# Row scores and maxima thirteen pairs of tiles ahead of the key scores instead of sixteen

## The chip, the cores and the metric

The kernel runs on one core of a Trainium2 chip. The metric is the device time of one execution in microseconds (us), the median of several runs. The core has a matrix engine (TensorE, PE in the profile), a vector engine (VectorE, DVE), an activation engine (ScalarE, ACT), a general engine (GpSimd, POOL) and an engine that only issues transfers (SyncE, SP). Each works through its own list of instructions in order, and they meet at semaphores: an instruction list may stand at "wait until this semaphore has reached n".

## The reference, cut to what matters

One transformer block on `x` of shape (8, 512, 128): eight sequences of 512 tokens, 128 channels.

```
q, k, v = heads(layernorm(x) @ Wq.T + bq), ...     # 16 heads of 8 channels
attn = softmax(q @ k.T / sqrt(8)) * head_mask
x = x + (attn @ v) @ Wo.T + bo
x = x + moe(layernorm(x))      # shared expert + the 2 best of 8 experts, 128 -> 512 -> 128
```

## The kernel before, in words

The work has three parts. In the **opening** (to about 55 us) each of the 8 sequences is normalised, transposed and projected; q and k are each split into bf16 parts, stored to memory, and loaded again as operands of scores. In **attention** (about 55 to 414 us) softmax is computed with the maximum of each query row subtracted. In the **experts' part** (to the end) the rows have been scattered by expert and go through the feed-forward layers in tiles.

Attention goes over 8 sequences `b` and 4 groups of 4 heads `hg`; a group is numbered `g = 4b + hg`. For each group two kinds of scores are computed:

- **Row scores** (`row_scores`, L1344): 16 tiles of 128 queries by 512 keys, whose row maxima VectorE takes, two tiles (a **pair**) at a time (`row_max`, L956). So a group has 8 pairs.
- **Key scores** (`key_scores`, L1372): 16 tiles of 128 keys by 512 queries, one for each **step** s = 0 to 15. The maxima enter this product as two more rows of the query operand, so that ScalarE can take the exponential (`exps`, L817) straight from the bank and write `probs`.

Between the two the maxima of a group travel: GpSimd splits them into two bf16 parts (`max_split`, L485 and L487), TensorE transposes them (`max_rows`, L1397, called "mx"), ScalarE copies them out (`max_out`, L788), and SyncE loads them into the query operand with two small transfers (`load_shift`, L379). The first key score of a group waits for these (`s_sh`).

TensorE's list is written out by hand. In step s of group g it holds: the key score of step s; on every second step a pair of row scores of a later group; at s = MX_STEP (7) the mx of group g+1, which waits for GpSimd's split of group g+1; then half a key tile's product of probabilities and v (`pv`, L1387) in the steps that `PV_SLOTS` names; and a few extras for the sequence before (output projection at hg 1 step 2, transposes of the second layernorm's output at hg 2 step 11, router at hg 3 step 0, ranks at hg 3 step 13). Before the change the row scores in group g are those of group g+2, so rows run 16 pairs ahead of keys; the first 16 pairs are computed in the opening (`first_scores`, by `ROWS_EACH`, with the first mx behind pair `MX_AT`). Key scores use banks 7, 0 and 1 in turn; the row scores hold banks 2 to 5. In the last two groups, where no row scores are left, key scores also use banks 2 and 3 (`LATE_BANKS`); the first use of these waits until all maxima have been taken.

GpSimd's list in attention is `gather_and_route(b)`. It holds one split for each group, the gathers of v, and from b = 2 on eight indirect transfers (`route_step`, L611) that scatter the rows of sequence b-2 by expert. Each of these first waits for a number of exponentials of sequence b: `PUT_STEPS = (2, 5, 8, 11, 14, 17, 20, 23)`, that is, transfer n is issued once the exponential of step PUT_STEPS[n] is done, where 16 to 23 are steps 0 to 7 of hg 1. Behind them come the residual addition (L575), the scales of the second layernorm (`ln2_scales`, L536 to L550) and its application (`normalise_y`, L560).

VectorE's list takes one `row_max` for each pair, with short pieces of other work between.

Of the kernel before, what the change touches and what calls it, by code (L numbers as in the profile page):

```python
# [23 lines left out]
B, S, C = 8, 512, 128  # L24
H, D = 16, 8
J = 4
HG = H // J
P = 128
NT = S // P
# [11 lines left out]
NG = B * HG  # L41
K2 = 2
NC = NT * K2
# [13 lines left out]
def block_kernel(nc, x, WqT, WkT, WvT, WoT, bq, bk, bv, bo, head_mask, W1, b1, W2, b2, Wr, ident, iota8,  # L57
# [11 lines left out]
    with ctx:  # L69
# [165 lines left out]
        N_LD = 6  # L235
        ROWS_FROM, ROWS_EACH, MX_AT = 4, ((0, 1, 1), (1, 1, 2), (1, 1, 2), (1, 1, 2)), 10
        BK_X = 0
# [6 lines left out]

        MX_STEP = 7
        ROUTER_PAIRS = (1, 2, 3, 4, 5)
# [57 lines left out]
        for b in range(B):  # L304
            for hg in range(HG):
                for s in range(J * NT):
                    free = LATE_BANKS if b == B - 1 and hg >= HG - 2 else SCORE_BANKS
                    first_ones = [("mx", 0, 0)] if (b, hg, s) == (0, 0, 0) else []
                    for use in first_ones + [("key", b, hg, s)] + extras(b, hg, s):
                        bank = min(free, key=lambda k: held[k][0] if k in held else -1)  # L310
                        BANK[use], BEFORE[use] = bank, held[bank][1] if bank in held else None
                        held[bank] = (len(BANK), use)
# [157 lines left out]
        def _(pool):  # L470
# [80 lines left out]

            def normalise_y(b):

                pool.wait_ge(s_scale, b + 1)
                if b == 1:
                    pool.wait_ge(s_fill, 16)
                wait(pool, s_put, (b - 1) * (16 * NC))
                wait(pool, s_yTp, b - 1)
                for i in range(NT):
                    last = nc.gpsimd.tensor_scalar(y2s[b % 2][:, i, :, 0:C], x_sb[:, e_tile(b, i), :].unsqueeze(1).to_broadcast([P, K2, C]),  # L560
                                                   rstd[:, i:i + 1], neg_shift[:, i:i + 1], ALU.mult, ALU.add)
                last.then_inc(s_yn, 1)

# [88 lines left out]
            def gather_and_route(b):  # L652
                g, last = b * HG, b == B - 1
                max_split(g + 1)
                if b == 0:
                    prepare_tables()
                for n in range(NC):
                    if b == 0:
                        add_bias(n)
                    if n == NC // 2:  # L660
                        gather_v(b, 2)
                    if PUT_STEPS[n] > J * NT > PUT_STEPS[n - 1]:
                        max_split(g + 2)
                    if n == NC - 1 and b > 0:
                        residual(b - 1)
                    if b > 1:
                        route_step(b, n)
                gather_v(b, 3)
                max_split(g + 3)
                if b == 0:  # L670
                    fold_bias()
                if b > 0:
                    ln2_scales(b - 1)
                    normalise_y(b - 1)
                    y_row_ids(b - 1)
                if not last:
                    gather_v(b + 1, 0)
                    gather_v(b + 1, 1)
                    max_split(g + 4)
                if b > 0:  # L680
                    count_rows(b - 1)
                    find_slots(b - 1)
# [205 lines left out]
        def _(dve):  # L888
# [179 lines left out]
            for b in range(B):  # L1068
# [10 lines left out]
                first_max(b, 2 if len(first_rows(b, 1)) else 0)  # L1079
            for n in range(sum(sum(each) for each in ROWS_EACH), 2 * PAIRS):  # L1080
                row_max(n // PAIRS, n % PAIRS, n // PAIRS)
# [10 lines left out]
            def attend(b):  # L1092
                first, last = isinstance(b, int) and b == 0, isinstance(b, int) and b == B - 1
                for hg in range(HG):
                    g = b * HG + hg
                    ahead = not last or hg < HG - 2
                    for p in range(PAIRS):
                        if ahead:
                            row_max(g + 2, p, hg)
                        if 3 <= p < 7 and hg == 2:  # L1100
                            out_norm(b, 0, p - 3)
                        elif 3 <= p < 7 and hg == 0 and not first:
                            out_norm(b - 1, 1, p - 3)
                        if not first:
                            if hg == 1 and p >= 6:
                                ln2_stats(b - 1, p - 6)
                            if hg == 3 and p in ROUTER_PAIRS:
                                router_step(b - 1, ROUTER_PAIRS.index(p))
# [192 lines left out]
        def _(pe):  # L1301
# [155 lines left out]
            for b in range(B):  # L1457
# [10 lines left out]
                for n in first_rows(b, 2 if len(first_rows(b, 1)) else 0):  # L1468
                    first_scores(n)
            for n in range(sum(sum(each) for each in ROWS_EACH), J * NT):  # L1470
                first_scores(n)
# [3 lines left out]
            def attend(b):  # L1475
                first, last_b = b == 0, b == B - 1
                for hg in range(HG):
                    for s in range(J * NT):
                        key_scores(b, hg, s)
                        for a in ROW_TILES[s % J]:  # L1480
                            if hg < HG - 2:
                                row_scores(b, hg + 2, s // J * J + a)
                            elif not last_b:
                                row_scores(b + 1, hg - 2, s // J * J + a)
                        for kind, *which in extras(b, hg, s):
# [174 lines left out]
```

## Time and profile before

| | |
|---|---|
| median of 3 runs | 619.14 us (618.2 to 620.69) |
| the profiled execution | 616.48 us, span of the profile 614.3 us |
| TensorE busy | 594.2 us (97% of the span) |
| VectorE busy | 497.7 us (81%) |
| ScalarE busy | 455.0 us (74%) |
| GpSimd busy | 278.9 us (45%) |
| mean granted clock of TensorE | 0.994 |

The profile gives for each engine its instructions in order of time, with start and length in us. "[0.77 <-ACT probs L817]" behind a row is the idle time of the engine before it and what ended it. Matrix products overlap each other, so a row with x8 whose length is 0.65 occupies the engine for less: the start of the next row tells. A transfer's row on GpSimd or SyncE is its issue, not its landing.

### The profile page before, as it was taken

How to read it: one execution, taken by the hardware profiler on the slowest of the kernel's cores; microseconds unless marked ns; L12 is line 12 of the kernel's file. 1: busy time of each engine (PE TensorE's matmuls, PEld its weight loads, DVE VectorE, ACT ScalarE, POOL GpSimd, SP SyncE). 2: the span in 40 equal slices, each digit the busy share in tenths (PEclk: the TensorE clock that was granted, in tenths of full speed). 3: DMA queues.
4: the chain of work that ended last, by engine and by line, in shares of the span. 5: the costliest groups of instructions: out<-in, count | busy, mean ns of one | idle time of the engine just before them, and what ended most of it. 6: DMA issues, size and time to landing. Idle time of an engine off the chain costs nothing.

```text
span 614.3 us, 21564 instructions
## 1 busy us (share of the span) xinstructions
PE 594.2 (97%) x8083; PEld 413.3 (67%) x8083; DVE 497.7 (81%) x1081; ACT 455.0 (74%) x968; POOL 278.9 (45%) x475
## 2 busy tenths in 40 slices
PE   5797999999999999999999999999999999999997
PEld 2443557555665665665665665556799999999966
DVE  7789999999999999999999999715657777777558
ACT  3984999888888888888888888894355566666551
POOL 5856620134434434534534525536835555555500
PEclk9898999999999999999999999999999999999999
DMA  6497774222222222312322312001322222222173
GB/s 174 136 296 256 228 209 126 57 65 56 84 59 59 84 55 59 89 49 61 85 54 59 97 42 59 20 3 36 91 53 71 69 69 69 70 67 73 44 271 149
DMA packets 43820, 57.63 MB, mean 94 GB/s; under 512 B 11114, under 2 KB 31466, under 8 KB 43738
## 3 DMA queue, kind: packets, MB, share of 16 engines
q1 hardware_dynamic: 39418, 47.59, 27.0%
q0 software_dynamic: 4320, 8.89, 4.4%
q8 instruction: 58, 0.95, 0.7%
q14 instruction: 24, 0.20, 0.1%
HBM read 35.76 MB, written 20.42 MB: 91 GB/s over the span
## 4 chain that ended last, share of the span: by engine, by line
PE 88%; ACT 3%; POOL 2%; DVE 2%; DMA 2%; issue 2%; SPq 1%; POOLq 0%; DVEq 0%; ACTq 0%
PE ps L1372 18%; PE ps L1344 18%; PE ps L1387 18%; PE ps L1581 10%; PE ps L1569 10%; PE ps L1530 3%; PE ps L1521 3%; PE ps L1406 1%; PE ps L1423 1%; PE ps L1559 1%; DMA x_sb<-in_x 1%; POOL slots L611 1%; PE ps L1326 1%; ACT xn L725 1%; ACT probs L817 1%
## 5 line engine op out<-in xcount | busy, mean ns | idle before, releaser
L956 DVE TENSOR_REDUCE mx<-ps 128x2 f32<-128x1024 f32 x256 | 307.3, 1213 | 26.0 <-PE ps L1344 19.4
L817 ACT ACTIVATE probs<-ps 128x512 f32<-128x512 f32 x512 | 298.1, 600 | 32.6 <-PE ps L1372 13.2
L1372 PE MATMUL ps<-q_op,k_op 128*32 128x512 bf16 x2048 | 206.5, 382 | 1.3 <-DVE mx L956 1.0
L1344 PE MATMUL ps<-k_op,q_op 96*32 96x512 bf16 x2048 | 162.2, 382 | 2.2 <-DVE mx L956 2.0
L1387 PE MATMUL ps<-probs,v_op 128*32 128x256 f32 x2048 | 160.3, 378 | 0.0
L871 ACT ACTIVATE probs<-ps,b_cur 128x128 f32<-128x128 f32 x284 | 80.8, 368 | 60.5 <-PE ps L1569 59.8
L703 POOL DMA_INDIRECT results<-rest,row_id x71 | 71.6, 1009 | 68.6 <-DVE rest L1226 50.1
L1344 PEld LDWEIGHTS ps<-k_op,q_op 96*32 96x32 bf16 x2048 | 63.5, 97 | 53.5 <-DVE mx L956 14.7
L1387 PEld LDWEIGHTS ps<-probs,v_op 128*32 128x32 f32 x2048 | 71.5, 109 | 38.8
L1372 PEld LDWEIGHTS ps<-q_op,k_op 128*32 128x32 bf16 x2048 | 65.2, 96 | 44.7 <-issue 2.5
L611 POOL DMA_INDIRECT slots<-route_sb,slot_u x64 | 63.5, 992 | 49.6 <-ACT probs L817 41.6
L1581 PE MATMUL ps<-k_op,probs 128*128 128x128 f32 x568 | 75.1, 275 | 0.0
L1569 PE MATMUL ps<-xn,qk 128*128 128x128 f32 x568 | 75.0, 275 | 0.0
L1569 PEld LDWEIGHTS ps<-xn,qk 128*128 128x128 f32 x568 | 69.1, 192 | 0.1
L1581 PEld LDWEIGHTS ps<-k_op,probs 128*128 128x128 f32 x568 | 69.0, 192 | 0.2
L485 POOL CAST mx_parts<-mx 128x16 bf16<-128x16 f32 x32 | 6.2, 195 | 91.1 <-DVE mx L956 91.1
L1219 DVE COPY xn<-ps 128x128 f32<-128x128 f32 x71 | 20.7, 291 | 29.0 <-PE ps L1559 28.8
L842 ACT ACTIVATE probs<-ps,b_sb 128x512 f32<-128x512 f32 x32 | 21.9, 686 | 24.4 <-PE ps L1521 22.0
L1530 PEld LDWEIGHTS ps<-w_sb,probs 128*128 128x128 f32 x256 | 29.7, 192 | 2.4 <-issue 2.4
L1214 DVE COPY k_op<-w_sb 128x512 f32 x71 | 30.5, 429 | 0.0
L1210 DVE COPY qk<-w_sb 128x512 f32 x71 | 29.7, 419 | 0.7 <-issue 0.7
L1530 PE MATMUL ps<-w_sb,probs 128*128 128x128 f32 x256 | 30.2, 276 | 0.0
(164 smaller groups left out, 553.1 us busy)
## 6 DMA issues: line engine op xcount, KB each, us to landing
q_op<-q_scr SPq DMA_DIRECT2D x96, 96.0 KB
k_op<-k_scr SPq DMA_DIRECT2D x96, 96.0 KB
w_sb<-in_W SPq DMA_DIRECT2D x18, 256.0 KB, 4.0
probs<-slots SPq DMA_DIRECT2D x71, 64.5 KB, 1.8
q_scr<-probs SPq DMA_DIRECT2D x8, 384.0 KB, 3.6
k_scr<-probs SPq DMA_DIRECT2D x8, 384.0 KB, 4.0
k_scr<-probs SPq DMA_DIRECT2D x8, 256.0 KB, 4.4
probs<-results SPq DMA_DIRECT2D x4, 512.0 KB, 6.3
```

Source lines behind the costliest of these rows:

```text
L611: nc.gpsimd.indirect_dma_start(slots, bass.IndirectOffsetOnAxis(slot_u[:, K2 * i + k:K2 * i + k + 1], 0), y2s[b % 2][:, i, k, :], None).th ...
L703: nc.gpsimd.indirect_dma_start(results, bass.IndirectOffsetOnAxis(row_id[:, v, h:h + 1], 0), r_tile[:, v, h, :], None).then_inc(s_res[v], 16)
L817: nc.scalar.activation(probs[:, i, j, :], ps[:, BANK["key", b, hg, s], :], ACT.Exp, scale=float(D) ** -0.5).then_inc(s_exp, 1)
L871: nc.scalar.activation(hid_tile[:, par, c, :], ps[:, BK_TU + 2 * par + c // 2, TR * (c % 2):TR * (c % 2 + 1)], ACT.Gelu_apprx_tanh, bias=b ...
L956: nc.vector.reduce_max(mx[:, slot % 2, 2 * p:2 * p + 2], ps[:, bank:bank + 2, :], AX.X).then_inc(s_max, 1)
L1214: nc.vector.tensor_copy(w2_cur[v], w2_sb[:, e, :, :]).then_inc(s_w2c, 1)
L1344: last = nc.tensor.matmul(ps[c, BK_A + a % 4, :], q_op[hg][0:SH, j, P * i + c.start:P * i + c.stop], k_op[hg][0:SH, j, :], start=True, sto ...
L1372: last = nc.tensor.matmul(ps[c, bank, :], k_op[hg][:, j, P * i + c.start:P * i + c.stop], q_op[hg][:, j, :], start=True, stop=True)
L1387: last = nc.tensor.matmul(ps[32 * j:32 * j + 32, BK_O, cols], v_op[:, hg, i, j, :], probs[:, i, j, cols], start=(hg % 2 == 0 and i == 0 an ...
L1530: last = nc.tensor.matmul(ps[:, DN0 + b % 2, C * i:C * (i + 1)], hid[:, b % 2, c, P * i:P * (i + 1)], w2_sb[:, E, c, :], start=(c == 0), s ...
L1569: last = nc.tensor.matmul(ps[:, BK_TU + 2 * par + c // 2, TR * (c % 2):TR * (c % 2 + 1)], w1_cur[:, v, P * c:P * (c + 1)], yT_tile[:, par, ...
L1581: last = nc.tensor.matmul(ps[:, BK_TD + par, C * h:C * (h + 1)], hid_tile[:, par, c, P * h:P * (h + 1)], w2_cur[v][:, c, :], start=(c == 0 ...
```

## The change

Rows run 13 pairs ahead of keys. The opening computes 13 pairs instead of 16, three fewer. In attention the row scores of group g are now the last three pairs of group g+1 and the first five of group g+2; row scores end inside group 30 of 0 to 31 instead of with group 29. The mx of group g+1 moves from step 7 to step 9 of group g. On GpSimd the splits move too, since the last maxima of group g+1 are now taken inside group g, and `normalise_y` is cut in two halves with a split between. The late banks are used in the last group only.

```diff
-        ROWS_FROM, ROWS_EACH, MX_AT = 4, ((0, 1, 1), (1, 1, 2), (1, 1, 2), (1, 1, 2)), 10
+        ROWS_FROM, ROWS_EACH, MX_AT = 4, ((0, 1, 1), (1, 1, 1), (1, 1, 1), (1, 1, 1)), 9
-        MX_STEP = 7
+        MX_STEP, FIRST_PAIRS = 9, 13
-                    free = LATE_BANKS if b == B - 1 and hg >= HG - 2 else SCORE_BANKS
+                    free = LATE_BANKS if b == B - 1 and hg == HG - 1 else SCORE_BANKS
...
-            def normalise_y(b):
+            def normalise_y(b, half):
...
-                for i in range(NT):
+                for i in range(NT // 2 * half, NT // 2 * (half + 1)):
...
             def gather_and_route(b):
                 g, last = b * HG, b == B - 1
-                max_split(g + 1)
                 if b == 0:
                     prepare_tables()
                 for n in range(NC):
                     if b == 0:
                         add_bias(n)
+                    if n == 3:
+                        max_split(g + 1)
                     if n == NC // 2:
                         gather_v(b, 2)
-                    if PUT_STEPS[n] > J * NT > PUT_STEPS[n - 1]:
-                        max_split(g + 2)
                     if n == NC - 1 and b > 0:
                         residual(b - 1)
                     if b > 1:
                         route_step(b, n)
                 gather_v(b, 3)
-                max_split(g + 3)
+                max_split(g + 2)
                 if b == 0:
+                    max_split(g + 3)
                     fold_bias()
-                if b > 0:
+                else:
                     ln2_scales(b - 1)
-                    normalise_y(b - 1)
+                    normalise_y(b - 1, 0)
+                    max_split(g + 3)
+                    normalise_y(b - 1, 1)
                     y_row_ids(b - 1)
...
@@ VectorE
-            for n in range(sum(sum(each) for each in ROWS_EACH), 2 * PAIRS):
+            for n in range(sum(sum(each) for each in ROWS_EACH), FIRST_PAIRS):
...
-                        if ahead:
-                            row_max(g + 2, p, hg)
+                        pair = g * PAIRS + FIRST_PAIRS + p
+                        if pair < NG * PAIRS:
+                            row_max(pair // PAIRS, pair % PAIRS, pair // PAIRS)
...
@@ TensorE
-            for n in range(sum(sum(each) for each in ROWS_EACH), J * NT):
+            for n in range(sum(sum(each) for each in ROWS_EACH), FIRST_PAIRS):
                 first_scores(n)
...
-                            if hg < HG - 2:
-                                row_scores(b, hg + 2, s // J * J + a)
-                            elif not last_b:
-                                row_scores(b + 1, hg - 2, s // J * J + a)
+                            tile = (b * HG + hg) * (J * NT) + 2 * FIRST_PAIRS + s // J * J + a
+                            if tile < NG * (J * NT):
+                                row_scores(tile // (HG * J * NT), tile // (J * NT) % HG, tile % (J * NT))
```

## Rows read from the trace of the kernel before

**Rows 1.** The page: the chain of work that ended last, by engine.

```profile
PE 88%; ACT 3%; POOL 2%; DVE 2%; DMA 2%; issue 2%; SPq 1%; POOLq 0%; DVEq 0%; ACTq 0%
```

**Rows 2.** Busy time by stretch: length, each engine, PEclk (granted clock), DMA share, GB/s.

```profile
52.50:57.00 4.50, 2.54 (x44) 0.73 (x36) 4.50 (x5) 1.90 (x5) 3.09 (x4) 0.99 0.23 77
...
56.50:60.50 4.00, 4.00 (x48) 1.68 (x44) 3.74 (x9) 2.32 (x5) 2.89 (x8) 0.57 0.91 306
...
157.10:202.70 45.60, 45.58 (x805) 27.61 (x803) 42.11 (x57) 39.46 (x73) 19.85 (x46) 1.00 0.25 67
...
396.00:412.60 16.60, 16.51 (x283) 8.97 (x286) 2.90 (x18) 15.98 (x35) 6.41 (x21) 1.00 0.01 3
```

**Rows 3.** Waits from 66 to 385 us: total, times, longest.

```profile
POOL slots L611 <- ACT probs L817: 39.3, 43, 2.1
...
PEld ps L1344 <- DVE mx L956: 7.4, 15, 0.5
```

**Rows 4.** TensorE in order of time, sequence 2, hg 0, from step 7.

```profile
148.95 0.22 PE L1397 MATMUL ps<-id_bf,mx_parts 128*32 128x128 bf16 x1
...
149.59 0.65 PE L1344 MATMUL ps<-k_op,q_op 96*32 96x512 bf16 x8
150.03 0.65 PE L1372 MATMUL ps<-q_op,k_op 128*32 128x512 bf16 x8
```

**Rows 5.** ScalarE there: the exponentials from step 8 on.

```profile
149.93 2.17 ACT L817 ACTIVATE probs<-ps 128x512 f32<-128x512 f32 x4
```

**Rows 6.** GpSimd: transfer n = 2, first and last of six sequences.

```profile
150.80 0.96 POOL L611 DMA_INDIRECT slots<-route_sb,slot_u  x1 [0.77 <-ACT probs L817]
...
378.97 0.96 POOL L611 DMA_INDIRECT slots<-route_sb,slot_u  x1 [1.07 <-ACT probs L817]
```

**Rows 7.** TensorE: step 9 of hg 1 in sequence 2; mx in sequence 7.

```profile
162.03 0.43 PE L1372 MATMUL ps<-q_op,k_op 128*32 128x512 bf16 x4
...
377.12 0.22 PE L1397 MATMUL ps<-id_bf,mx_parts 128*32 128x128 bf16 x1
```

**Rows 8.** GpSimd in hg 1 of sequence 2.

```profile
160.16 0.97 POOL L611 DMA_INDIRECT slots<-route_sb,slot_u  x1 [2.00 <-ACT probs L817]
...
162.61 0.99 POOL L611 DMA_INDIRECT slots<-route_sb,slot_u  x1 [0.17 <-ACT probs L817]
163.63 0.47 POOL L528 TENSOR_TENSOR v_op<-v_all,bv_sb 128x128 f32<-128x128 f32 x1
```

**Rows 9.** GpSimd in hg 2 of sequence 2: the second layernorm applied.

```profile
171.64 2.17 POOL L560 TENSOR_SCALAR route_sb<-x_sb,rstd,neg_shift 128x256 f32<-128x256 f32 x4
```

**Rows 10.** TensorE there: the key scores of steps 9 and 10.

```profile
172.43 0.70 PE L1372 MATMUL ps<-q_op,k_op 128*32 128x512 bf16 x8
```

**Rows 11.** All engines, end of the opening and the first group.

```profile
48.45 0.19 POOL L485 CAST mx_parts<-mx 128x16 bf16<-128x16 f32 x1
...
49.08 0.22 PE L1397 MATMUL ps<-id_bf,mx_parts 128*32 128x128 bf16 x1 [1.17 <-POOL mx_parts L487]
49.23 1.13 PE L1326 MATMUL ps<-xnT,wk_sb 128*128 128x512 f32 x2
...
50.28 0.62 PE L1344 MATMUL ps<-k_op,q_op 96*32 96x512 bf16 x8
...
53.36 2.26 POOL L493 TENSOR_TENSOR probs<-rest,probs 128x512 bf16<-128x512 f32 x2 [4.43 <-ACT probs L742]
...
55.60 0.39 PE L1372 MATMUL ps<-q_op,k_op 128*32 128x512 bf16 x4
...
57.42 0.21 POOL L485 CAST mx_parts<-mx 128x16 bf16<-128x16 f32 x1 [0.97 <-DVE mx L956]
...
60.78 6.22 POOL L631 TENSOR_TENSOR x_sb<-x_sb,bo_sb 128x512 f32<-128x512 f32 x5
...
62.47 0.61 PE L1372 MATMUL ps<-q_op,k_op 128*32 128x512 bf16 x8
```

**Rows 12.** TensorE: first key scores of group 30.

```profile
395.98 0.61 PE L1372 MATMUL ps<-q_op,k_op 128*32 128x512 bf16 x8 [0.99 <-DVE mx L956]
```

More of the change, by code:

```diff
@@ L550, in ln2_scales @@
                 nc.gpsimd.tensor_tensor(neg_shift[:, :], neg_mean[:, :], rstd[:, some], ALU.mult).then_inc(s_scale, 1)
-            def normalise_y(b):
[L554 to L558, printed above, removed]
-                for i in range(NT):
+            def normalise_y(b, half):
+                if half == 0:
+                    pool.wait_ge(s_scale, b + 1)
+                    if b == 1:
+                        pool.wait_ge(s_fill, 16)
+                    wait(pool, s_put, (b - 1) * (16 * NC))
+                    wait(pool, s_yTp, b - 1)
+                for i in range(NT // 2 * half, NT // 2 * (half + 1)):
                     last = nc.gpsimd.tensor_scalar(y2s[b % 2][:, i, :, 0:C], x_sb[:, e_tile(b, i), :].unsqueeze(1).to_broadcast([P, K2, C]),
                                                    rstd[:, i:i + 1], neg_shift[:, i:i + 1], ALU.mult, ALU.add)
-                last.then_inc(s_yn, 1)
+                if half == 1:
+                    last.then_inc(s_yn, 1)
             def y_row_ids(b):
@@ L1095, in attend @@
                     g = b * HG + hg
-                    ahead = not last or hg < HG - 2
                     for p in range(PAIRS):
-                        if ahead:
-                            row_max(g + 2, p, hg)
+                        pair = g * PAIRS + FIRST_PAIRS + p
+                        if pair < NG * PAIRS:
+                            row_max(pair // PAIRS, pair % PAIRS, pair // PAIRS)
                         if 3 <= p < 7 and hg == 2:
```

## The prediction

> **What bounds the kernel now.** I read the page first: the chain that ended last is 88% TensorE [rows 1]. Then the busy time by stretch: in a middle sequence, 45.60 us long, TensorE is busy 45.58 us, VectorE 42.11, ScalarE 39.46 and GpSimd 19.85 [rows 2]. TensorE has no slack there, so its work costs full price, and so does anything it waits for. Then the waits from 66 to 385 us: GpSimd stands 39.3 us behind exponentials, 43 times, before a scatter transfer, and the row scores wait 15 times for a maximum [rows 3]. Last, the timelines around the mx. GpSimd has over half its time free, but its list is in order: what matters is not how much it does but behind which wait the split stands.
>
> **The change, part by part.** The work is the same: 256 pairs, 512 key scores, 32 splits. Only places change, so every term is a wait lost or made.
>
> *Two sizes used throughout.* From the start of a split (48.45) to its mx on TensorE (49.08) is 0.63 us [rows 11]. A pair of row scores occupies TensorE for 150.03 - 149.59 = 0.44 us, and a key score, half as many products of the same width, for 0.22 [rows 4]; the mx itself holds it for about 0.05 (the estimate is from its place beside a pv of which it delays the end).
>
> *hg 0 of sequences 2 to 7.* Before, the split of group g+1 was at the head of the list and over long before its mx. Now it stands behind transfer n = 2, which waits for the exponential of step 8, while the mx stands in step 9. In sequence 2 exponential 8 starts at 149.93 and transfer 2 at 150.80 [rows 5, 6]. With the mx and its copy gone from step 7 this comes about 0.15 earlier (an estimate, half of that copy's time and the mx's own): transfer at 150.65, over at 151.61, split, mx at 151.63 + 0.63 = 152.26. TensorE arrives after key score 9: 150.03 - 0.05 + 0.22 = 150.20 [rows 4]. It waits **2.06 us**. Nothing can be put in: behind the mx in TensorE's list stand key score 10, the row scores and pv, and ScalarE, with its three banks emptied, waits for those. The distance from mx to transfer 2 is 1.85 in sequence 2 (150.80 - 148.95) and in the last of the six (378.97 - 377.12) [rows 4, 6, 7], so it recurs six times.
>
> *hg 1 of sequences 2 to 7.* The split of group g+2 now stands behind the whole loop: transfer 6 (at 160.16, released by the exponential of step 4), the residual addition, transfer 7 at 162.61 and the gather of v, over at 163.63 + 0.47 = 164.10 [rows 8]. Then 0.03 + 0.63: mx at 164.76. TensorE is through key score 9 at 162.03 - 0.05 + 0.22 = 162.20 [rows 7]. It waits **2.56 us**, again six times. This chain starts from a step of the same group, so the wait in hg 0 does not use it up.
>
> *hg 2 of sequences 1 to 6.* The split of group g+3 stands behind the scales and the first half of the layernorm: 171.64 + 2.17 / 2 = 172.73, plus 0.02 + 0.63 = 173.38 [rows 9]; TensorE arrives at 172.43 - 0.05 + 0.22 = 172.60 [rows 10]. That is 0.78; the statistics ahead come some 0.08 earlier, so **0.7 us**. In sequence 7 ScalarE sets the pace by then and TensorE arrives later; I take nothing. In hg 3, and in hg 0 and 1 of sequences 0 and 1 apart from the first group, no transfer stands before the split and the third pair's maximum is taken around step 6: nothing.
>
> *Given back.* During a wait VectorE catches up. The 15 waits of row scores for a maximum [rows 3] are about 0.2 us each in TensorE's spacing; two a sequence fall behind the new wait of hg 0: **-0.4** for each of six sequences.
>
> *The opening and the first group.* Before the last v projection stand two pairs fewer, about 0.55 each (0.62 long at 50.28, less the overlap), and the k projection, 1.05 between 49.23 and 50.28, moves ahead of the mx into the 1.17 that TensorE waited for it [rows 11]. ScalarE copies v and then the maxima of group 0, and the loads of these release key score 0 (55.60): all come 1.1 + 1.05 = 2.15 earlier. But the split of group 1 moves from ahead of the tables to behind the tables and four bias additions. GpSimd's list from the third parts at 53.36 to the additions at 60.78 took 7.42, of which 0.97 was a wait for a maximum and about 0.45 the old split: 6.0 is left. Begun at 53.36 - 2.15 = 51.2 it is through at 57.2; four additions of 6.22 / 5 make 5.0, so 62.2; mx at 62.8. Key score 10 before: 62.47 + 0.22 = 62.69 [rows 11]. So by step 10 the gain of 2.15 is all spent, +0.1. The wait is 1 to 4 us long, and the stretch behind a thin one had a granted clock of 0.57 over 4.00 us, about 3.4 us of it at 1.2 instead of 2.4 GHz [rows 2]. Bounds: no such stretch more than before (0), or one more (+1.7). With a little for a late load of shift rows I take **+1.0** for the opening.
>
> *The end.* Before, group 30 began with a wait until all maxima were taken: 0.99 idle before the key score at 395.98 by the row, about 1.2 with the modelled end of the product before it [rows 12]. It goes, since group 30 keeps three banks. In its place three pairs, 3 x 0.44 = 1.3 us, come into the stretch from 396.00 to 412.60, where TensorE is busy 16.51 of 16.60 and ScalarE 15.98 [rows 2]. What it has to spare there lies between 0.09 and the whole 1.3, as the ends of products are modelled and ScalarE is nearly full too; I take 0.6. So 1.3 - 0.6 - 1.2 = **-0.5**; bounds -1.2 and +0.1.
>
> *Sum.* 1.0 + 6 x (2.06 + 2.56 - 0.4) + 6 x 0.7 - 0.5 = 1.0 + 25.3 + 4.2 - 0.5 = **+30.0 us**. Against the profiled execution's 616.48 that is 646.5; the median of the runs is 2.66 higher, 619.14, which gives 649.1. I put 648.
>
> Of the clock the rows show this: it fell to the lower level in the stretch from 56.50, after TensorE had been busy, in pieces, for 2.54 us of 4.50, and stayed at the upper one (1.00) behind the single wait of 1.0 us before 395.98 [rows 2, 12]. The Trainium skill (TensorE: Matmul & The Clock Gate, "HAM oscillation — how this bites in real kernels") tells of a kernel whose matrix engine waits once in each round of its loop and whose clock falls every time. The trace of before has no recurring wait, so no row shows it here; by that account the sum would be the first rival's, by the rows it stays as above.
>
> **The rivals.** *The clock falls behind the new waits (0.12).* For it: the stretch from 56.50 [rows 2]. Against: between the new waits TensorE works some 8 us without a gap, and a wait of 1.0 us brought no fall. A fall lasts about 3.4 us and costs half, 1.7; behind each of the 12 waits over 2 us that is 20 us: about 668; behind some of them, 655 to 665.
>
> *Half of it (0.12).* One of the two kinds of wait doesn't appear as read: GpSimd gets to the split of hg 0 or of hg 1 in time, or TensorE recovers a part from lags I count as fixed. For it: the gaps of VectorE and ScalarE behind TensorE are short and I read them from one sequence. Then about 13 to 16 us less: 633 to 636.
>
> *Faster (0.07).* TensorE isn't held at the mx, since it comes to step 9 no earlier than the split. It decides if the mx could run 2.6 us later than its place, two to four steps, without harm. Then only the ends count: -2.15 and -0.5, so 616.5. Against: the mx is in one list with what follows, and 150.20 is well before 152.26.
>
> *Nothing (0.03).* Small waits and the gains at the ends cancel: 617 to 622.
>
> *As summed (0.66):* 641 to 656 (bounds: opening -2.15 to +3, each wait by 0.3 us either way over 18 of them, end as above).
>
> **How the numbers follow.** The range leaves out faster and nothing (0.10) and the upper part of the clock's case (about 0.08), and takes in most of the half case: 634 to 658. A measurement of this kernel tells about 0.5%, 3 us, from no change. Slower by more: 0.66 + 0.12 + 0.12 = 0.90; within: 0.03; faster: 0.07.
>
> **What the profile after would show.** Right: TensorE's rows L1397 with idle before them that GpSimd's L487 ended, about 2 us in hg 0 and 2.5 us in hg 1 from sequence 2 on, 0.7 in hg 2, nothing in hg 3; sequences 2 to 6 of about 50.5 us instead of 45.6; sequence 1 of about 46.3; a first key score near 53.4 and a long wait at the first mx; no wait before group 30; ScalarE idle at key score 10. Wrong: if L1397 shows no idle, the reading of the lists is at fault; if the idle is there and sequences grow more than it, look at the granted clock behind it; if they grow less, the lag of VectorE and ScalarE was worth more than 0.4.

## The result and the profile after

The change makes the kernel slower: median 655.37 us (649.38 to 659.03, 10 runs) beside 618.33 us for the kernel before on the same chip (616.34 to 620.69, 10 runs). The ratio is 1.0591, 95% interval 1.0554 to 1.0627. The profiled execution took 659.26 us, with a span of 657.1; it is one of the slower ones, just above the ten timed: its mean granted clock is 0.974, that of the ten 0.977 to 0.987. Before it was 616.48 and 614.3.

The chain that ended last has less TensorE in it and more GpSimd; before, TensorE was 88% and GpSimd 2% [rows 1].

```profile
PE 72%; POOL 11%; issue 5%; DVE 4%; ACT 4%; DMA 3%; SPq 1%; POOLq 0%; ACTq 0%; DVEq 0%
```

GpSimd itself did no more than before: 278.2 us busy, 42% of the span. What TensorE waited for from 66 to 450 us (engine, line, what it waited for; total, times, longest):

```profile
PE ps L1401 <- POOL mx_parts L487: 26.6, 17, 2.2
...
PEld ps L1376 <- DMA q_op<-mxT: 4.4, 4, 2.8
...
PEld ps L1348 <- DVE mx L960: 0.9, 3, 0.4
```

L1401 is the mx, 1397 before; L1376 the key scores, L1348 the row scores. The wait of row scores for a maximum went from 7.4 us in 15 pieces [rows 3] to 0.9 in three. The mx rows on TensorE, in order of time; the bracket is TensorE's idle time and what ended it:

```profile
158.90 0.23 PE L1401 MATMUL ps<-id_bf,mx_parts 128*32 128x128 bf16 x1 [1.86 <-POOL mx_parts L487]
172.86 0.23 PE L1401 MATMUL ps<-id_bf,mx_parts 128*32 128x128 bf16 x1 [2.14 <-POOL mx_parts L487]
...
210.56 0.23 PE L1401 MATMUL ps<-id_bf,mx_parts 128*32 128x128 bf16 x1 [1.85 <-POOL mx_parts L487]
226.22 0.23 PE L1401 MATMUL ps<-id_bf,mx_parts 128*32 128x128 bf16 x1 [2.16 <-POOL mx_parts L487]
237.22 0.23 PE L1401 MATMUL ps<-id_bf,mx_parts 128*32 128x128 bf16 x1 [0.30 <-POOL mx_parts L487]
...
416.25 0.24 PE L1401 MATMUL ps<-id_bf,mx_parts 128*32 128x128 bf16 x1 [1.85 <-POOL mx_parts L487]
431.89 0.23 PE L1401 MATMUL ps<-id_bf,mx_parts 128*32 128x128 bf16 x1 [2.15 <-POOL mx_parts L487]
443.11 0.23 PE L1401 MATMUL ps<-id_bf,mx_parts 128*32 128x128 bf16 x1 [1.38 <-POOL mx_parts L487]
```

In all six sequences from 2 on, hg 0 waits 1.84 to 1.86 us and hg 1 2.14 to 2.16; hg 2 waits about 0.3 in sequences 3 to 6 and 1.38 in sequence 7; hg 3 never. GpSimd in hg 0 and in hg 1 of sequence 3 shows why (before, transfers at the same places: [rows 6, 8]):

```profile
209.04 0.96 POOL L613 DMA_INDIRECT slots<-route_sb,slot_u  x1 [1.01 <-ACT probs L821]
210.00 0.20 POOL L485 CAST mx_parts<-mx 128x16 bf16<-128x16 f32 x1
210.29 0.21 POOL L487 TENSOR_TENSOR mx_parts<-mx,mx_parts 128x16 bf16<-128x16 f32 x1
...
222.79 1.30 POOL L577 TENSOR_TENSOR x_sb<-x_sb,rest 128x512 f32<-128x512 f32 x1
224.26 0.98 POOL L613 DMA_INDIRECT slots<-route_sb,slot_u  x1 [0.17 <-ACT probs L821]
225.26 0.47 POOL L528 TENSOR_TENSOR v_op<-v_all,bv_sb 128x128 f32<-128x128 f32 x1
225.66 0.21 POOL L485 CAST mx_parts<-mx 128x16 bf16<-128x16 f32 x1
```

In hg 0 the split follows the transfer without a gap, in hg 1 the transfer and one addition for v: it was ready to go and had no turn. Two stretches of the new kernel, then, in the columns of [rows 2] (granted clock third from the end): one behind the wait at 172.86, and all of sequence 4 to 5, from one output projection to the next.

```profile
174.00:178.00 4.00, 4.00 (x51) 2.46 (x44) 2.25 (x2) 2.25 (x4) 0.00 (x0) 0.57 0.02 4
...
268.86:320.66 51.80, 47.48 (x807) 26.23 (x803) 42.48 (x57) 40.33 (x73) 19.70 (x47) 0.97 0.22 57
```

The granted clock fell behind five of the twelve waits of about 2 us: those at 172.86, 210.56, 276.39, 364.40 and 416.25. TensorE counts as fully busy in such a stretch, since its products take longer. Output projections follow each other in 48.3, 53.3, 50.2, 51.8, 51.9 and 51.9 us, where before it was 45.6. The first and the one of 50.2 hold no fall, that of 53.3 two, the others from sequence 4 on one each: a fall costs about 1.65.

The opening and the first sequence:

```profile
49.89 0.21 PE L1401 MATMUL ps<-id_bf,mx_parts 128*32 128x128 bf16 x1 [0.33 <-POOL mx_parts L487]
...
55.94 0.62 PE L1376 MATMUL ps<-q_op,k_op 128*32 128x512 bf16 x4 [2.25 <-DMA q_op<-mxT]
...
64.02 0.23 PE L1401 MATMUL ps<-id_bf,mx_parts 128*32 128x128 bf16 x1 [0.92 <-POOL mx_parts L487]
...
81.29 0.40 PE L1376 MATMUL ps<-q_op,k_op 128*32 128x512 bf16 x4 [2.27 <-DMA q_op<-mxT]
```

Key score 0 is not earlier than before (55.60, [rows 11]); it waits 2.25 for its shift rows. At 81.29, in hg 2 of sequence 0, a key score waits 2.27 for shift rows again. The chain there (start, length, what):

```profile
75.19 0.26 ACT mxT L792
75.45 0.02 issue
75.47 0.51 SPq L379
75.97 0.04 issue
76.02 5.23 DMA q_op<-mxT
81.25 0.04 issue
```

The second of two loads of 4 KB lands 5.2 us after its issue, behind the weights of the experts, while the transfer engines were busy for 0.80 to 1.03 of the time (76 to 82 us); half of the 64 such loads in this execution land within 1.8 us. The Trainium skill (DMA: Bandwidth & Descriptors, "Anatomy of one DMA — SWDGE (gpsimd) path") gives a fixed cost of about 2.0 us for a transfer that GpSimd issues. These are issued by SyncE; their median is near that figure, and this one took more than twice as long.

The opening itself ran slower here than it need have, and not by the change. Its granted clock was at the lower level from 16.98 for 6.8 us; before it was there for 3.4 us. Below is the stretch from 16 to 24 us in the change and in the kernel that loads the experts' weights in sequence 1 (it comes later in this document; its opening is the same, and its clock stayed up), in the columns of [rows 2]:

```profile
16.00:24.00 8.00, 6.14 (x18) 3.99 (x19) 4.63 (x19) 7.00 (x15) 5.72 (x6) 0.57 0.29 98
...
16.00:24.00 8.00, 5.23 (x28) 3.45 (x29) 4.88 (x20) 7.87 (x18) 5.72 (x6) 1.00 0.29 99
```

In that other execution the first mx came at 48.22 and key score 10 at 62.74; in the change at 49.89 and 64.03. So the rows of the opening above hold some 1.3 us that the change did not bring.

### The profile page after: what moved, and what is told of

Read it like the earlier page. It is cut to its first block, busy times and chain, and to the rows that moved or that the text cites. A ratio compares the mean times of both kernels' runs of the same rounds, so it can differ in the third digit from the quotient of the medians.

```text
span 657.1 us, 21564 instructions
## 1 busy us (share of the span) xinstructions
PE 608.2 (93%) x8083; PEld 413.5 (63%) x8083; DVE 504.9 (77%) x1081; ACT 460.1 (70%) x968; POOL 278.2 (42%) x475
## 4 chain that ended last, share of the span: by engine, by line
PE 72%; POOL 11%; issue 5%; DVE 4%; ACT 4%; DMA 3%; SPq 1%; POOLq 0%; ACTq 0%; DVEq 0%
PE ps L1391 14%; PE ps L1376 13%; PE ps L1348 12%; PE ps L1584 10%; PE ps L1572 10%; POOL slots L613 4%; PE ps L1533 3%; PE ps L1524 3%; ACT probs L821 2%; DMA q_op<-mxT 1%; PE ps L1410 1%; PE ps L1427 1%; PE ps L1562 1%; PE ps L1330 1%; DMA x_sb<-in_x 1%
## 5 line engine op out<-in xcount | busy, mean ns | idle before, releaser
L821 ACT ACTIVATE probs<-ps 128x512 f32<-128x512 f32 x512 | 301.8, 598 | 51.2 <-PE ps L1376 28.9
L1376 PE MATMUL ps<-q_op,k_op 128*32 128x512 bf16 x2048 | 212.0, 391 | 5.3 <-DMA q_op<-mxT 5.1
L1348 PE MATMUL ps<-k_op,q_op 96*32 96x512 bf16 x2048 | 164.9, 390 | 0.9 <-DVE mx L960 0.9
L1391 PE MATMUL ps<-probs,v_op 128*32 128x256 f32 x2048 | 163.8, 388 | 0.0
L1376 PEld LDWEIGHTS ps<-q_op,k_op 128*32 128x32 bf16 x2048 | 63.2, 97 | 54.2 <-issue 7.5
L1348 PEld LDWEIGHTS ps<-k_op,q_op 96*32 96x32 bf16 x2048 | 64.4, 99 | 49.9 <-issue 7.6
L1401 PE MATMUL ps<-id_bf,mx_parts 128*32 128x128 bf16 x32 | 7.2, 226 | 28.0 <-POOL mx_parts L487 27.8
```

Of the source, the lines that this page charges most:

```text
L821: nc.scalar.activation(probs[:, i, j, :], ps[:, BANK["key", b, hg, s], :], ACT.Exp, scale=float(D) ** -0.5).then_inc(s_exp, 1)
L1348: last = nc.tensor.matmul(ps[c, BK_A + a % 4, :], q_op[hg][0:SH, j, P * i + c.start:P * i + c.stop], k_op[hg][0:SH, j, :], start=True, sto ...
L1376: last = nc.tensor.matmul(ps[c, bank, :], k_op[hg][:, j, P * i + c.start:P * i + c.stop], q_op[hg][:, j, :], start=True, stop=True)
L1391: last = nc.tensor.matmul(ps[32 * j:32 * j + 32, BK_O, cols], v_op[:, hg, i, j, :], probs[:, i, j, cols], start=(hg % 2 == 0 and i == 0 an ...
```

## The experiments

Three groups: is it the order of GpSimd's list or the lead (the first four); what is each wait worth, alone (the next two); what do the opening and the ends do (the last five). Every ratio is to the kernel before on the same chip. Its median was 618.09 beside the first four, 618.11 beside the next four and 618.98 beside the last three. "Less than the change" compares with 655.37, measured on another chip, where the kernel before had 618.33. Each kernel was profiled in one execution.

### Lead of 13 pairs, splits moved forward

```diff
-                    if n == 3:
+                    if n == (1 if b == 0 else 2):
                         max_split(g + 1)
...
+                    if n == NC - 1:
+                        max_split(g + 2)
...
                 gather_v(b, 3)
-                max_split(g + 2)
...
+                    max_split(g + 3)
                     normalise_y(b - 1, 0)
-                    max_split(g + 3)
                     normalise_y(b - 1, 1)
```

> The change with its four splits moved forward in GpSimd's list: that of group g+1 before transfer 2 (in sequence 0 behind two additions of the bias instead of four), of g+2 before the residual addition, of g+3 before the layernorm. Lead of 13 pairs, mx at step 9. If the late splits are the cause: no mx waits over 0.4 us, sequences of 45.6 to 46 us, the mean clock back near 0.99, and, with the opening's 2.15 us kept and perhaps 2 to 3 us lost once to a late load of shift rows in sequence 0, 614 to 620 us, ratio to before 0.993 to 1.003. Rival, that the shorter lead itself or the mx at step 9 costs the time: the waits move to VectorE's maxima or to the shift rows and the time stays above 635.

Measured: 626.99 us, ratio 1.0109 (1.0073 to 1.0144). 28.4 us of the 37 are gone by the order of a list alone, and with them the waits of the mx. But it did not come down to the 614 to 620 expected. What is left (66 to 450 us):

```profile
PE ps L1377 <- DMA q_op<-mxT: 5.1, 5, 2.8
...
PE ps L1402 <- POOL mx_parts L487: 0.2, 1, 0.2
```

Key scores wait for shift rows, 2.79 us at 80.38, with a fall of the clock behind it, and 0.5 to 0.7 in four later groups. The two steps by which the mx was moved back were two steps of slack for the transfer.

### Lead of 16 pairs, splits late

The kernel before, with the changed `gather_and_route` and `normalise_y` and

```diff
-        MX_STEP = 7
+        MX_STEP = 9
```

> The kernel before, lead of 16 pairs, with only GpSimd's list of the change and the mx at step 9. If the late splits are the cause: waits of about 1.9 us in hg 0 and 2.1 in hg 1 of sequences 2 to 7 and 0.3 to 0.8 in hg 2, about 4.6 to 5 us a sequence, and some falls of the clock of 1.7 us each: 645 to 657 us. Rival, that it takes the shorter lead: 617 to 622 us.

Measured: 657.16 us, ratio 1.0616 (1.0543 to 1.0689): as slow as the change itself, with none of its shorter lead, and just above the 645 to 657 expected. The mx rows are the same, 1.85 in hg 0 and 2.14 or 2.15 in hg 1 (below one of sequence 3), and the wait ahead of group 30 [rows 12] is still there:

```profile
225.34 0.29 PE L1401 MATMUL ps<-id_bf,mx_parts 128*32 128x128 bf16 x1 [2.15 <-POOL mx_parts L487]
...
436.81 0.40 PE L1376 MATMUL ps<-q_op,k_op 128*32 128x512 bf16 x4 [0.98 <-DVE mx L960]
```

So the lead of 13 is not the cause; the late splits, which came with it, are. The kernel above shows that this lead does not need them.

### The mx at step 9, alone

> The kernel before with nothing but the mx at step 9 instead of 7. If the late splits are the cause this does next to nothing except that the shift rows land 1.3 us later relative to the next group: 618 to 622 us. Rival, that the later mx makes the key scores of each group wait for their shift rows: 31 groups by 0.5 us or more, above 634.

Measured: 625.53 us, ratio 1.0098 (1.0067 to 1.0129), more than expected.

```profile
82.04 0.40 PE L1372 MATMUL ps<-q_op,k_op 128*32 128x512 bf16 x4 [3.73 <-DMA q_op<-mxT]
```

This load takes 6.7 us behind the experts' weights, and the clock falls behind the wait, at 82 to 85. The other sequences have 45.9 to 47.1 us instead of 45.6; those without a wait for shift rows have 45.9, with no single wait to show for it. TensorE's small waits for exponentials grow from 1.0 us to 8.5 (weight loads of the key scores, 66 to 385 us). So the position of the mx, which the prediction costed at nothing, is worth 7.4 us by itself; some 5.4 of it is the wait at 82.04 and the fall behind it.

### Splits moved forward and the mx at step 8

The first kernel of this section with `MX_STEP = 8`.

> As the first of these, the mx at step 8. If what is left there is the late load of shift rows in sequence 0, it falls by 0.65 us or a little more, unless the split is not ready at step 8 and the mx waits some tenths in each group: 613 to 620 us.

Measured: 620.79 us, ratio 1.0040 (1.0014 to 1.0066), just above the 613 to 620 expected. The wait at 80.38 is down to 0.97 (at 78.34) and has no fall of the clock behind it. 0.4 us a sequence more than before stay, 46.07 instead of 45.63, as with the mx at step 9 alone.

### One wait at a time: hg 0

The changed kernel with one line:

```diff
-                    if n == 3:
+                    if n == (3 if b == 0 else 2):
                         max_split(g + 1)
```

> The changed kernel with one thing undone: in sequences 1 to 7 the split of group g+1 stands ahead of transfer n = 2 again, in place of behind it. Everything else of the change stays. This takes away the wait at the mx of hg 0 in six sequences (1.85 to 1.86 us each by the rows of the changed kernel, 11.1 together) and nothing else. My theory, that each wait costs its own length and where the granted clock fell behind it 1.7 us more: the clock fell behind 3 of the 6 waits of hg 0, so 11 to 16 us less than the changed kernel, 639 to 645. Rival, that one wait of a sequence is a regulator and the other grows when it goes (the lists only shift against each other): the waits at the mx of hg 1 grow from 2.15 to 3 or more and the time stays at 650 or above. Rival, that the waits lie beside other lags: less than 8 us less.

Measured: 642.28 us (641.46 to 645.24), ratio 1.0398 (1.0364 to 1.0433), 13.1 less than the change. The waits of hg 1 stay at 2.14 to 2.16; those of hg 0 are gone but one of 0.20. The waits don't regulate each other. Of the six left, three had a fall of the clock behind them. One with and one without:

```profile
167.00:172.00 5.00, 4.60 (x81) 2.92 (x81) 3.10 (x5) 3.39 (x7) 0.26 (x2) 1.00 0.08 20
...
216.00:222.00 6.00, 5.53 (x73) 3.47 (x77) 2.73 (x4) 2.91 (x6) 0.34 (x2) 0.72 0.04 12
```

### One wait at a time: hg 1

```diff
+                    if n == NC - 1:
+                        max_split(g + 2)
...
                 gather_v(b, 3)
-                max_split(g + 2)
```

> The changed kernel with another thing undone: the split of group g+2 stands ahead of the residual addition and transfer 7, in every sequence, in place of behind the whole loop and the gather of v. This takes away the wait at the mx of hg 1 in six sequences (2.14 to 2.16 us each, 12.9 together). My theory: with the falls of the clock behind some of them 13 to 18 us less than the changed kernel, 637 to 643. In sequence 1 nothing changes (no transfer there). A small wait may stay, since transfer 6 is still ahead of the split: under 0.4 us each. Rival, that the wait of hg 0 grows in exchange: its rows above 2.2 us, the time at 648 or above. Together with the kernel that undoes hg 0 the two savings should add up to the 28 to 32 us by which the kernel with all splits moved forward is faster than the changed one, less 2 to 4 for hg 2 and the first group.

Measured: 635.5 us (633.92 to 637.43), ratio 1.0285 (1.0256 to 1.0315), 19.9 less than the change and more than expected: the six waits of hg 0 stay at 1.85 each, and in the profiled execution the clock fell behind none of them.

```profile
110.00:430.00 320.00, 305.63 (x5346) 176.84 (x5342) 276.17 (x372) 268.52 (x486) 127.09 (x301) 1.00 0.21 57
```

The granted clock is 1.00 over all 320 us. In the changed kernel the same stretch has 0.97. So 12.9 us of the 19.9 are the waits of hg 1 as the rows count them, and the rest fits the falls that went, those behind hg 0 among them. The projections follow each other in 47.8 to 48.3: 45.6, the wait of 1.85, and 0.3 to 0.8, of which 0.2 is a part of the wait that the row leaves out (see below).

The two single repairs give 33.0 us together, where 24 to 30 was expected; the kernel with all splits moved forward gave 28.4. That one has its own wait of 2.79 for shift rows with a fall behind it, which the two here (1.42 and 1.56, no fall) don't have.

### The experts' weights in sequence 1

```diff
-                if hg == 0:
+                if b == 0:
...
-                for e in range(hg, NE, HG):
+                for e in range(hg, NE if b == 1 else 0, HG):
...
-                    if first:
-                        load_experts(hg)
-                        if hg == 1:
-                            fill_slots()
+                    if first and hg == 1:
+                        fill_slots()
+                    if (b == 0 and hg == 0) or b == 1:
+                        load_experts(b, hg)
```

> The changed kernel, but the 16 loads of the experts' weights are issued by SyncE in sequence 1 in place of sequence 0, in the same places of its list (two small biases stay in sequence 0). It tests one suspected cost: in sequence 0 the load of the shift rows for hg 2 took 5.2 us from issue to landing behind the weights, key score 0 waited 2.3 us, and the granted clock fell at 82 to 85. My theory: that wait and that fall go, 3.5 to 4 us less than the changed kernel up to the projection of sequence 0; sequence 1 may get a part of it back, as the weights now travel there beside its own loads (0 to 4 us). In all 651 to 655.5. Rival, that the landing is late for another reason (the operands of later groups in the same queue): the wait before key score 0 of hg 2 stays above 1.5 us.

Measured: 650.43 us (650.27 to 653.62), ratio 1.0540 (1.0509 to 1.0570), 4.9 less, a little more than expected. The wait at 81 and the fall behind it are gone, and sequence 1 has no wait for shift rows in exchange: the projection of sequence 0 comes at 111.56 instead of 117.07. Of these 5.5 us, 1.3 were there at key score 10 already, from the clock in the opening. And 2.27 us is what the wait cost in one execution: where the weights stayed in sequence 0 and the code around the load is that of the change, it was 1.56 (hg 1 repaired), 1.42 (hg 0 repaired) and 0.50 (the own queue, below), without a fall. So how much of the 4.9 this wait explains is not shown. All twelve waits at the mx are as before; here the clock fell behind three, all in hg 0 (at 203.13, 254.98 and 357.03).

### The late banks, alone

The kernel before with `hg == HG - 1` in place of `hg >= HG - 2` for the late banks.

> The kernel before with one part of the change alone: the late banks are used in group 31 only, no longer in group 30. The lead stays at 16 pairs and all splits where they were. The wait of 0.99 (about 1.2 with the modelled end before it) until all maxima are taken goes from before group 30; in exchange group 30 has three banks in place of five. My theory: the wait goes and ScalarE, nearly full there (15.98 of 16.60 us), gives back a part or all of it as waits for banks: 616.5 to 618.5 where the kernel before has 618.1, the same by what can be measured. Rival, that three banks cost more than the wait: 619 or above, with TensorE waiting for exponentials in group 30.

Measured: 618.14 us, ratio 0.9996 (0.9976 to 1.0016): the same. The wait for all maxima before group 30 is gone; TensorE's only wait left there (390 to 420 us) is

```profile
PE ps L1397 <- ACT probs L817: 0.2, 1, 0.2
```

From the last output projection (386.30) to the first transposes behind the last group (423.99) it takes 37.69 us, before 385.21 to 423.31, 38.10. So 0.4 of the 1.2 us is a gain, too little to be seen in the time; the rest is given back in that stretch, where group 30 has three banks for five (weight loads of key scores wait 2.4 us for exponentials, before 1.0). The projection itself is 1.09 later here, a difference that comes from ahead of it and is no part of this edit: a key score at 78.53 waited 1.34 for its shift rows, with the code of the kernel before.

### The first shift rows in a queue of their own

```diff
                 if b == B - 1:
                     max_out(0, 0)
+                    act.wait_ge(s_mxT, 1)
+                    for a in range(SHIFTS):
+                        n = J * NT
+                        nc.scalar.dma_start(q_op[0][SH + a:SH + a + 1, :, :].rearrange("o j (n t) -> o (j n) t", t=P),
+                                            mxT[n * a:n * (a + 1), 0, :]).then_inc(s_sh[0], 16)
```

and SyncE's `load_shift(0, 0)` taken out.

> The changed kernel, but the two loads of the first group's shift rows are issued by ScalarE, in a queue of their own, right behind its copy of the maxima, in place of by SyncE behind the stores of the parts. It tests why the opening gained nothing. In every kernel so far key score 0 came at 55.3 to 56.0, however early the maxima were copied (in two of them TensorE waited 3.2 and 3.7 us for it). My theory: the loads stand in SyncE's queue behind the stores issued before them, and land when those are through; in their own queue they take some 2 us, key score 0 comes at 53.5 to 54.5, and, since the split of group 1 still stands behind the tables and the additions, the first mx waits all the longer and step 10 is not earlier. In all 653 to 656. Rival, that the transfer engines are full whatever the queue: key score 0 stays at 55.3 or later.

Measured: 656.76 us (655.7 to 657.72), ratio 1.0605 (1.0580 to 1.0630): no gain.

```profile
50.07 0.25 ACT L790 ACTIVATE mxT<-ps 32x128 bf16<-32x128 f32 x1
50.35 1.25 ACTq L808 DMA_DIRECT2D q_op<-mxT  x2
...
54.64 0.62 PE L1379 MATMUL ps<-q_op,k_op 128*32 128x512 bf16 x4 [2.61 <-DMA q_op<-mxT]
...
63.73 0.23 PE L1404 MATMUL ps<-id_bf,mx_parts 128*32 128x128 bf16 x1 [2.62 <-POOL mx_parts L485]
```

The issue is over at 51.60 and the data there 3 us later, in its own queue too. Key score 0 is 1.3 us earlier than in the change, but only 0.6 earlier than in the kernel with the weights in sequence 1 (55.26), which has the same opening with the clock up. So a queue of its own helps little while the transfer engines are full. The mx waits 1.7 us longer than in the change, as expected, since the key scores ahead of it come earlier. Something that was not expected adds to it: the issue holds ScalarE for 1.3 us, so GpSimd gets the third parts, which stand ahead of the split in its list, 1.45 us later (this kernel, then the one with the weights in sequence 1):

```profile
52.35 2.26 POOL L491 TENSOR_TENSOR probs<-rest,probs 128x512 bf16<-128x512 f32 x2 [4.26 <-ACT probs L744]
...
50.90 2.26 POOL L493 TENSOR_TENSOR probs<-rest,probs 128x512 bf16<-128x512 f32 x2 [2.83 <-ACT probs L746]
```

With the weights in sequence 1 the first mx behind key score 0 came at 62.36, without a wait; here it came at 63.73.

### All repairs, and the kernel before with two of them

The fourth kernel with the weights in sequence 1 and ScalarE's queue for the first shift rows:

> A version meant to beat both: the lead of 13 pairs with all splits moved forward and the mx at step 8 (620.8 us so far), with the experts' weights loaded in sequence 1 and the first shift rows loaded by ScalarE in a queue of their own. From the 618.7 us of span: the wait for shift rows of 0.97 at 78 goes, and key score 0 comes 1.5 to 2 us earlier, with the split of group 1 no longer in its way: 617 to 619 us. The 0.44 us more for each sequence stay, so a clear win over the kernel before is not to be expected. Rival, that the opening's gain is lost again at the first mx: 620 or above.

Measured: 620.35 us, ratio 1.0031 (1.0011 to 1.0052): above the 617 to 619 expected and where the rival had it. The projection of sequence 0 comes at 111.18, 0.23 earlier than before, and 46.06 us a sequence eat that up. The best that was found for a lead of 13 pairs is 0.3% slower than the kernel before.

The kernel before with the late banks in group 31 only and ScalarE's queue:

> The kernel before with the late banks in group 31 only and the first shift rows loaded by ScalarE in a queue of their own. Here the maxima were copied at 52.6, the load landed at 55.5, but two pairs of row scores stood on TensorE up to 55.6 anyway, at the pace of VectorE. So by my theory the load is hidden and nothing changes: 617.5 to 618.5 where the kernel before has 618.1. Rival, that key score 0 waits for the load: 616 or 617.

Measured: 618.45 us, ratio 0.9987 (0.9966 to 1.0008): the same. None of these versions is measurably faster than the kernel before.

## Why the prediction was right or wrong

The forecast of a slower kernel held, and 655.37 lies in the range; but 37 us came where the sum said 30, and the range reached that far because it took in part of a rival, the falls of the clock, that the sum itself left out. The sum was made against one profiled execution, whose span grew by 42.8. The terms, span against span, waits as the rows give them:

| term | predicted | profile after |
|---|---|---|
| opening and sequence 0, to its projection | +1.0 | +5.7 (111.41 to 117.07) |
| six waits in hg 0 | 6 x 2.06 | 6 x 1.85 |
| six waits in hg 1 | 6 x 2.56 | 6 x 2.15 |
| hg 2 | 6 x 0.7, none in sequence 7 | 4 x 0.3, and 1.38 in sequence 7 |
| given back | -0.4 a sequence | +0.35 a sequence is left over |
| clock | none behind the waits at the mx | five falls of 1.65, 8.3 |
| end | -0.5 | +0.1 |

Summed: 5.7 + 11.1 + 12.9 + 2.6 + 2.1 + 8.3 + 0.1 = 42.8. The +0.35 is what the other terms leave over, and it depends on how a wait is counted; see below.

**The waits in hg 0 and hg 1** were read rightly, in place, cause and number, and by the two single repairs each is worth at least its length (13.1 us for 11.1, 19.9 for 12.9), the rest in keeping with falls of the clock that went. The rows show 0.2 to 0.4 less than the estimate. The row's idle time starts at the modelled end of the product before it, where the estimate started at its issue. From start to start, in sequence 4:

```profile
260.18 0.40 PE L1376 MATMUL ps<-q_op,k_op 128*32 128x512 bf16 x4
262.42 0.23 PE L1401 MATMUL ps<-id_bf,mx_parts 128*32 128x128 bf16 x1 [1.84 <-POOL mx_parts L487]
```

262.42 - 260.18 - 0.22 for the key score itself is 2.02, where 2.06 was forecast. In the same way hg 1 of sequence 3 is 226.22 - 223.67 - 0.22 = 2.33 (2.56 forecast), and hg 2 there 0.51 (0.7).

**Given back.** The 15 waits of row scores did go, as forecast, 7.4 us to 0.9. By the rows the sequence without a fall, 50.18, is 45.63 + 1.85 + 2.15 + 0.30 and 0.25 more, where 0.4 less was said. Counted from start to start it is 45.63 + 2.02 + 2.33 + 0.51 and 0.31 less, and the three sequences behind it, less a fall each, give the same 0.3. So in these four the forecast of 0.4 given back came near. In the first two 0.7 us more than the waits and falls came together, 0.55 of it a wait for shift rows at 127.39. The step that failed is another: that the new place of the mx costs nothing in itself. The kernel with all splits forward and the mx at step 8 has 46.07 a sequence with hardly a wait at the mx, and the mx at step 9 in the kernel before 45.9. How much of that the change itself pays beside its long waits can't be read from its rows. Where the 0.3 to 0.4 us arise within a sequence is open: the rows show many small waits for exponentials, and in the kernel with the mx at step 8 the chain of work from 157 to 203 us has VectorE's row maxima in it for 10.2%, where before it has none.

**The opening.** The step that failed is the last part of "all come 2.15 earlier". The maxima did come earlier: with the clock up in the opening they were copied 2.46 earlier (50.06 for 52.52, the kernel with the weights in sequence 1), in the change only 0.79 (51.73), with the clock at the lower level for 3.4 us more than before. Neither helped key score 0. The load of shift rows was taken as a fixed lag. It is not, as the traces of four kernels show: issued at 52.80 it landed 1.8 to 2.2 us later (before), at 52.00 after 2.4 to 3.2 (the change), at 50.33 after 3.5 to 3.9 and at 50.56 after 4.0 to 4.6 (two repairs). Key score 0, which needs both loads, came at 55.94 with the loads issued at 52.00, at 55.26 with 50.33 and at 55.92 with 50.56: their landing follows the end of the traffic ahead of them (in the change a share of 1.00 from 50 to 52, 0.79 to 54 and 0.13 to 56) more than their issue. The forecast was +0.1 by step 10. It came to +1.56, and to +0.27 with the clock up (62.74), which is near for a wrong reason: the wait was at key score 0 (2.25; 3.24 with the clock up) and not at the mx (0.92; none), where 1 to 4 was said. Of the two bounds for the clock behind the thin stretch the upper one came: the lower level lasted 6.8 us from 54.53, where before it was 3.4 us from 56.91.

**Sequence 0.** The prediction put "a little for a late load of shift rows" into its 1.0. In the profiled execution it was 2.27 us and a fall of the clock, 4 us together; moving the weights took both away and gave 4.9 back in the median. The same load cost 0.50 to 1.56 us and no fall in three other executions with that code, so the size is not a fixed one. The slack was there to be read: the mx was moved two steps, 1.3 us, nearer to the key score that needs it, in the one stretch where the transfer engines are full.

**The end.** The wait before group 30 went as said, and by the late banks alone that was worth 0.4, not 1.2: the step took a wait's length for its price. In the change the stretch from the last output projection to the last transposes grew by 3.66, of which 2.15 and 1.38 are waits at the mx, and 0.13 is left for the three pairs more and the wait less (0.3 less counted from start to start, near the forecast of -0.5). That ScalarE's pace would cover the split in hg 2 of sequence 7 was wrong: TensorE waited 1.38.

**The rivals.** That half of the waits would not appear is out, as is "not held at the mx": both kinds recur six times. That the mx could stand later without harm is refuted by the mx at step 9 alone.

## What to carry to other kernels

When a buffer or a lead is made shorter, look at what has to be moved to keep the order, and cost that. Here some 2 us stay with a lead of 13 pairs when all is repaired; the other 35 came from the places of the splits, on an engine that is 42% busy, and of the mx, with the falls of the clock and the late loads that followed. For an instruction of half a microsecond that the bounding engine waits for, the price is what stands ahead of it in its own list, with the waits in it; and the slack of a transfer is to be counted where the transfer engines are fullest.

## What the runs showed of the hardware that was not expected

The granted clock falls behind some of a row of like waits, and the count differs from kernel to kernel. Of six waits of 1.85 us alone none (the repair of hg 1), of six of 2.15 three (the repair of hg 0), of the twelve together five, three, three and four (the change; the weights in sequence 1; the late splits with 16 pairs; the own queue for the first shift rows). Behind the wait for shift rows in sequence 0 it fell in the kernels where that was 2.27 to 3.73 us and stayed at 1.00 where it was 0.50 to 1.62. Between 16 and 24 us, where the work is the same in all kernels, it was at the lower level for 6.8 us (the change), 3.4 us (before) or not at all (the weights in sequence 1). Runs of the changed kernel differ accordingly, 649.38 us at a mean clock of 0.987 and 659.03 at 0.977, where those of the kernel before lie within 4.4 us. A fall costs 1.65 to 1.7 us each time it comes.
